# Graph network on one Trainium2 core: the one-hots of the last three passes read a constant in PSUM and one operand in SBUF

**Profile.** One profiled execution on the slowest core, in us unless ns is written; L12 is line 12 of the kernel. 1 busy time (PEld: TensorE's weight loads), 2 busy tenths in 40 slices (PEclk: granted clock), 3 DMA queues, 4 the chain that ended last, 5 costly groups with the idle time before them and its releaser, 6 DMA issues. The chain is left out here.

```text
span 12491.3 us, 170269 instructions
## 1 busy us (share of the span) xinstructions
PE 5616.2 (45%) x40026; PEld 4139.9 (33%) x40027; DVE 4312.5 (35%) x17287; ACT 2396.2 (19%) x7580; POOL 9486.4 (76%) x8348
## 2 busy tenths in 40 slices
PE   5666666555555555532333333333333333333334
PEld 3322233344444444432222222322222232222223
DVE  6666666644444444452111111211111121111111
ACT  3656566422222222220000000000000000000000
POOL 6777777688888888866777777577777767777776
PEclk9999999999999999996555555555555555555555
DMA  5555555445455555541111111111111111111111
GB/s 143 150 148 146 138 139 138 96 61 62 61 62 61 61 61 61 62 74 24 19 19 19 19 19 19 20 19 19 19 19 19 19 22 19 19 19 19 19 19 23
DMA packets 805261, 671.24 MB, mean 54 GB/s; under 512 B 418113, under 2 KB 664067, under 8 KB 802966
## 3 DMA queue, kind: packets, MB, share of 16 engines
q0 software_dynamic: 452736, 234.14, 17.3%
q1 hardware_dynamic: 349897, 430.53, 13.0%
q10 hardware_dynamic: 2588, 6.12, 0.1%
HBM read 562.94 MB, written 107.13 MB: 54 GB/s over the span
## 5 line engine op out<-in xcount | busy, mean ns | idle before, releaser
L780 POOL DMA_INDIRECT edges<-table,rows x4992 | 5094.4, 1021 | 1787.2 <-issue 1398.5
L1144 POOL DMA_INDIRECT sums<-rows,idx x1664 | 2621.5, 1575 | 576.0 <-issue 435.8
L864 PE MATMUL psum_acc<-arena,edges 128*48 128x128 f32 (+1 forms) x4992 | 1122.3, 418 | 2405.8 <-DVE edges L838 2405.8
L535 POOL DMA_INDIRECT rows<-table,idx x1668 | 1709.5, 1025 | 543.8 <-issue 475.2
L864 PE MATMUL psum_exp<-arena,edges 128*48 128x128 f32 (+1 forms) x4992 | 1123.8, 418 | 2173.0 <-DVE edges L838 2173.0
L864 PEld LDWEIGHTS psum_acc<-arena,edges 128*48 128x48 f32 (+1 forms) x4992 | 957.5, 199 | 2569.0 <-DVE edges L838 2526.9
L864 PEld LDWEIGHTS psum_exp<-arena,edges 128*48 128x48 f32 (+1 forms) x4992 | 958.8, 199 | 2338.8 <-DVE edges L838 2296.7
L838 DVE TENSOR_TENSOR edges<-edges,w 128x384 f32<-128x384 f32 x416 | 238.9, 574 | 3532.4 <-DMA edges<-table,rows 3532.4
L795 ACT CAST rows<-srow 128x16 int32 x312 | 63.4, 204 | 6342.1 <-DVE edges L838 6309.4
L1065 PE MATMUL psum_exp<-arena,onet 128*128 x6144 | 432.8, 219 | 1384.7 <-DVE onet L988 1384.5
L1065 PEld LDWEIGHTS psum_exp<-arena,onet 128*128 128x128 bf16 x6144 | 341.3, 116 | 1519.9 <-issue 1496.2
(11 more groups left out here) (195 smaller groups left out, 7790.4 us busy)
## 6 DMA issues: line engine op xcount, KB each, us to landing
drow<-rows_dram SPq DMA_DIRECT2D x832, 128.0 KB
lrow<-in_logit_rows SPq DMA_DIRECT2D x416, 256.0 KB
edges<-table,rows POOLq DMA_INDIRECT x4992, 2.4
srcrow<-rows_dram SPq DMA_DIRECT2D x416, 128.0 KB
hid_dram<-hid SPq DMA_DIRECT2D x416, 96.0 KB
hid<-hid_dram SPq DMA_DIRECT2D x416, 96.0 KB
rows<-table,idx POOLq DMA_INDIRECT x1668
sums<-rows,idx POOLq DMA_INDIRECT x1664, 4.1
```

Source lines behind the costliest of these rows:

```text
L535: pool.indirect_dma_start(out=rows[:, u, 0:width], out_offset=None, in_=src_table, in_offset=bass.IndirectOffsetOnAxis(ap=idx[:, u:u + 1], ...
L780: pool.indirect_dma_start(out=ring[:, u, 0:cols], out_offset=None, in_=src_table, in_offset=bass.IndirectOffsetOnAxis(ap=idx_light[:, u:u ...
L864: last = nc.tensor.matmul(picks[j % HOTS][0:cols, 0:P], ring[:, j * LT + u, 0:cols], hot[:, j % HOTS, u, :], start=(u == 0), stop=(u == LT ...
L1144: pool.indirect_dma_start(out=sums[c], out_offset=bass.IndirectOffsetOnAxis(ap=idx[:, slot:slot + 1], axis=0), in_=rows[:, slot, 0:CS], in ...
```

**Timings so far.**

| what | value |
|---|---|
| median of 3 runs | 12491.12 us (12486.13 to 12498.5) |
| the profiled execution's own time | 12493.05 us |
| its span, first to last instruction | 12491.3 us |
| its mean granted TensorE clock | 0.77 of full speed |

**Task.**

```
h = relu(layernorm(x));  x = x + segment_sum(h[src] * edge_weight, dst)            # layer 0
h = relu(layernorm(x));  x = x + L1(h)     # gate from an MLP on edge_attr, summed by src, then a layernorm
h = relu(layernorm(x));  x = x + elu(segment_sum(h[src] * softmax(e by dst), dst)) # layer 2
h = relu(layernorm(x));  y1 = segment_sum(h[src] * edge_weight, dst)               # layer 3
                         y2 = segment_sum(y1[src] * edge_weight, dst)
                         x = x + (h + y1 + y2) / 3
```

**Patch.** The one-hots are made by another instruction with other operands.

- A constant bank `step` in PSUM holds j - p in partition p and column j (node offset minus partition), written once in the setup.
- `begin` holds for each group its first node plus p, in partition p: one column to a group, on all 128 partitions. It is read as a scalar for each partition.
- The one-hot is then (`step` + `begin`) == `dstf`: `step` from PSUM, `begin` as the scalar, `dstf` as the only tensor operand in SBUF. Its result is the same as before.
- The first nodes are no longer kept in an SBUF tensor of their own (`bases`). Each pass loads them from HBM, once to one partition (`moved`) and once to all partitions (`spread_i`), by two DMAs on SyncE's queue, and VectorE waits for them behind its memset. At the end of a round `begin` is moved on by 128 as `moved` is, behind a wait for the last weighted rows.
- To free a bank, `psum_acc` shrinks to one, and the second of the `picks` moves to `psum_comb[0]`. The two `psum_mlp` banks are now parts of one tensor.

```
--- before.py
+++ after.py
@@ -106,7 +106,6 @@
         lg = sb("lg", [P, TI])
         srow = sb("srow", [P, TI])
         ranges = sb("ranges", [1, NG * 2], i32)
-        bases = sb("bases", [1, NL], i32)
         rounds = sb("rounds", [1, 1], i32)
         ident = sb("ident", [CS, CS])
         node = sb("node", [P, NBW])
@@ -127,6 +126,8 @@
         idx_light = rows_flat[:, 0:LU].bitcast(i32)
         moved = rows_flat[0:1, LU:LU + NL].bitcast(i32)
         counts = rows_flat[0:1, LU + NL:LU + 2 * NL].bitcast(i32)
+        spread_i = rows_flat[:, LU + NL:LU + 2 * NL].bitcast(i32)
+        begin = rows_flat[:, LU + 2 * NL:LU + 3 * NL]
         onehot = sb("onehot", [P, G, P], bf16)
         onet = sb("onet", [P, GW], bf16)
         same = sb("same", [P, 2, G, P], bf16)
@@ -155,9 +156,12 @@
         def ps(name, shape):
             return ctx.enter_context(nc.psum_tensor(name, shape, f32))
 
-        psum_acc = ctx.enter_context(nc.psum_tensor("psum_acc", [P, 2, 512], f32))
+        psum_acc = ctx.enter_context(nc.psum_tensor("psum_acc", [P, 1, 512], f32))
+        psum_step = ps("psum_step", [P, 512])
+        step = psum_step[:, 0:P]
         psum_exp = [ps(f"psum_exp{r}", [P, 512]) for r in range(2)]
-        psum_mlp = [ps(f"psum_mlp{r}", [P, 512]) for r in range(2)]
+        psum_pair = ctx.enter_context(nc.psum_tensor("psum_pair", [P, 2, 512], f32))
+        psum_mlp = [psum_pair[:, r, :] for r in range(2)]
         psum_comb = [ps(f"psum_comb{r}", [P, 512]) for r in range(2)]
 
 
@@ -311,9 +315,8 @@
                     sp.dma_start(bases_dram[k], wk_i[0:QS, 2 * GS + k * GS // 2:2 * GS + (k + 1) * GS // 2]).then_inc(s_rangeout, 16)
                 sp.wait_ge(s_rangeout, 48)
                 sp.dma_start(ranges[0:1, :], ranges_dram.rearrange("q j -> (q j)").unsqueeze(0)).then_inc(s_rangein, 16)
-                sp.dma_start(bases[0:1, :], bases_dram[0].rearrange("q j -> (q j)").unsqueeze(0)).then_inc(s_rangein, 16)
                 sp.dma_start(counts, bases_dram[1].rearrange("q j -> (q j)").unsqueeze(0)).then_inc(s_rangein, 16)
-                sp.wait_ge(s_rangein, 48)
+                sp.wait_ge(s_rangein, 32)
                 sp.wait_ge(s_srowout, 32)
                 sp.wait_ge(s_lg, 16)
 
@@ -420,6 +423,7 @@
                 link(nv.tensor_scalar(ident[:, :], iota[0:CS, 0:CS], node[0:CS, 0:1], None, ALU.is_equal))
                 link(nv.tensor_reduce(out=rounds[:, :], in_=counts, axis=X_AXIS, op=ALU.max))
                 link(nv.tensor_scalar(rounds[:, :], rounds[:, :], 1.0, None, ALU.add))
+                link(nv.tensor_scalar(step, iota[:, 0:P], node[:, 0:1], None, ALU.subtract))
                 link(nv.tensor_scalar(far[:, :], node[:, :], -BIG, None, ALU.mult))
                 nv.tensor_copy(ea[:, GE:2 * GE], psum_mlp[0][0:NEL, 0:GE]).then_inc(s_ea, 1)
                 room = tbl_flat[:, 0:NB // 2 * C].rearrange("p (b c) -> p b c", c=C)
@@ -738,6 +742,7 @@
 
 
         s_moved = sem("s_moved")
+        s_bases = sem("s_bases")
         s_staged = sem("s_staged")
         s_landed_light = [sem(f"s_landed_light{j}") for j in range(LB)]
         s_ready = sem("s_ready")
@@ -749,7 +754,7 @@
         base_regs = [nc.vector.alloc_register(f"light_base{j}") for j in range(LB)]
         late_regs = [nc.vector.alloc_register(f"light_late{j}") for j in range(LAG)]
         moves_reg = nc.vector.alloc_register("light_moves")
-        picks = [psum_acc[:, 0, :], psum_acc[:, 1, :], psum_exp[0][:, :], psum_exp[1][:, :]]
+        picks = [psum_acc[:, 0, :], psum_comb[0][:, :], psum_exp[0][:, :], psum_exp[1][:, :]]
         BATCHES = -(-NB // BATCH)
 
         def light_rounds(eng, order):
@@ -764,6 +769,12 @@
             column = acc_t[0:cols, :]
 
             with nc.Block() as block:
+                @block.sync
+                def _(sp):
+                    first = bases_dram[0].rearrange("q j -> (q j)")
+                    sp.dma_start(moved, first.unsqueeze(0)).then_inc(s_bases, 16)
+                    sp.dma_start(spread_i, first.partition_broadcast(P)).then_inc(s_bases, 16)
+
                 @block.gpsimd
                 def _(pool):
                     times = light_rounds(pool, order)
@@ -805,7 +816,8 @@
                     if before is not None:
                         before(dve)
                     nv.memset(column, 0.0).then_inc(s_clear, 1)
-                    nv.tensor_copy(moved, bases[:, :]).then_inc(s_moved, 1)
+                    dve.wait_ge(s_bases, 32 * (order + 1))
+                    nv.tensor_scalar(begin, spread_i, node[:, 0:1], None, ALU.add).then_inc(s_moved, 1)
                     dve.wait_ge(s_clear, 1)
                     times = light_rounds(dve, order)
                     if order == 0:
@@ -830,10 +842,10 @@
                             base = [dve.snap(r, min_val=0, max_val=NPAD) for r in base_regs]
                             late = [dve.snap(r, min_val=0, max_val=NPAD) for r in late_regs] + base
                             for j in range(LB):
-                                nv.tensor_tensor(hot[:, j % HOTS, :, :],
-                                                 iota[:, ds(base[j], P)].unsqueeze(1).to_broadcast([P, LT, P]),
-                                                 dstf[:, ds(i * LU + j * LT, LT)].unsqueeze(2).to_broadcast([P, LT, P]),
-                                                 ALU.is_equal)
+                                nv.scalar_tensor_tensor(out=hot[:, j % HOTS, :, :], in0=step.unsqueeze(1).to_broadcast([P, LT, P]),
+                                                        scalar=begin[:, ds(i * LB + j, 1)],
+                                                        in1=dstf[:, ds(i * LU + j * LT, LT)].unsqueeze(2).to_broadcast([P, LT, P]),
+                                                        op0=ALU.add, op1=ALU.is_equal)
                                 dve.wait_ge(s_landed_light[j], done * (16 * LT // LB) + 16 * LT)
                                 nv.tensor_tensor(ring[:, j * LT:(j + 1) * LT, 0:cols], ring[:, j * LT:(j + 1) * LT, 0:cols],
                                                  weights[:, ds(i * LU + j * LT, LT)].unsqueeze(2).to_broadcast([P, LT, cols]),
@@ -842,7 +854,9 @@
                             for k in range(LAG):
                                 dve.reg_mov(late_regs[k], base[LB - LAG + k])
                             dve.reg_add(done_reg[dve], done_reg[dve], LB)
-                        nv.tensor_scalar(moved, moved, float(P), float(NPAD), ALU.add, ALU.min).then_inc(s_moved, 1)
+                        dve.wait_ge(s_ready, dve.snap(done_reg[dve]) + LB)
+                        nv.tensor_scalar(moved, moved, float(P), float(NPAD), ALU.add, ALU.min)
+                        nv.tensor_scalar(begin, begin, float(P), None, ALU.add).then_inc(s_moved, 1)
                     dve.reg_add(moves_reg, moves_reg, 1)
                     dve.wait_ge(s_moved, dve.snap(moves_reg))
                     dve.sem_inc(s_seen, 1)
```

11 lines of the change are left out of this document (6 added, 5 removed).

**Predicted.** POOL's back-to-back gathers bound the passes: 12493.05 - 324 (holding) + 0.6 (pass starts) + 0.3 (setup) = 12170 us for the profiled execution, 12168 us for the median; own range 12150 to 12190, 8 in 10 within 12148 to 12215.

**After the run.** Run time went down by 2.7%.

| | before | changed |
|---|---|---|
| median of four runs (us) | 12490.05 (12486.13 to 12498.5) | 12155.42 (12151.27 to 12163.63) |
| ratio, with its 95% interval | 1 | 0.9732 (0.9715 to 0.9749) |
| profiled execution, its span (us) | 12493.05, 12491.3 | 12157.03, 12155.3 |

The change makes the kernel 2.7% faster. The forecast of 12168 us was 13 us too high.

The account below looks back on a forecast made before the run.

Parts of the forecast that it names:

- What bounds: Three passes: POOL alone bounds them, gather behind gather, 1.25 us per gather and 9.98 us per group of eight.
- The holding behind the one-hot: Gathers held by the old one-hot, 0.52 us per one-hot, taken as gone: -324 us, bounds 0 and -324 us.
- the rows chosen for each part: L1015, L970 and L995 beside POOL's scatter: only L970, both operands in SBUF, holds it; so the new one-hot shouldn't.
- The skill's rule: Rival: tensor_tensor holds nobody, the long gathers have another cause at the same moment; 12492 us, 1 in 100.
- The length of the new instruction: New one-hot on VectorE: 1.21 to 1.28 us, taken as 1.25, hidden in an 8.7 us wait per group.
- The start of a pass: DMAs hidden under the memset, which itself holds the first gather; the new instruction may hold it too, +0.6 us in three passes.
- The end of a pass and the setup: Pass end: added wait and 0.3 us instruction hidden before the last sums; setup's new instruction costs 0.2 us, 0.3 with wait.
- What is late next: POOL's 1.25 us per gather, only the product by the weights in the way; its distance to the gathers shouldn't change.
- rival 4: Product by the weights takes over, most groups hold a gather by 0.37 us: 12270 to 12380 us, 5 in 100.

Follow-up runs that it names:

- experiment 5: Changed kernel plus one more one-hot instruction per group (512 elements, same kinds of operands, written to unused space): 12149.55 us, ratio 0.9716.
- Experiment 1: Changed kernel with the constant step in SBUF instead of PSUM, so the one-hot has two SBUF tensor operands: 12541.86 us, ratio 1.0029.
- experiment 2: Changed kernel with the one-hot as a tensor_tensor of step and dstf, without the scalar begin (sums not the reference's): 12148.5 us, ratio 0.9717.
- experiment 4: Kernel before, with the wait for the memset moved ahead of the copy of the first nodes: 12467.96 us, ratio 0.9971.
- experiment 3: Changed kernel with the wait for the memset moved ahead of the instruction that writes begin: 12127.46 us, ratio 0.9695.
- experiment 6: Kernel before plus one more 512-element one-hot instruction per group, both operands in SBUF, ahead of the real one: 12823.12 us profiled, ratio 1.033.

**Why the prediction was right, point by point.**

**What bounds.** POOL alone, gather behind gather, bounds the three passes. The result and experiment 5 show it: the time follows POOL's row, and 0.7 us more on VectorE per group change nothing.

**The holding behind the one-hot** was put at 324 us. The windows lost 340.2 - 14.4 = 325.8 us, 2 of them behind the product. One operand from PSUM and one from SBUF, with a scalar, holds nobody, as the rows chosen for each part had said. Experiment 1 shows that the second SBUF operand was the cause.

The step from these rows to the new one-hot was less safe than it reads, and there I was lucky. A fourth row of the same first part speaks against it, and the prediction didn't read it. L988 is a tensor_scalar like L995, with one tensor and a scalar per partition, both from SBUF:

```profile
2792.23 0.35 DVE L988 TENSOR_SCALAR onet<-drow,node 128x512 bf16<-128x512 uint16 x1 [0.32 <-issue]
2792.33 1.68 POOL L1144 DMA_INDIRECT sums<-rows,idx  x1 [0.30 <-issue]
```

The scatter ends 1.43 us after L988, the distance that it keeps to L970, and it takes 1.68 us, not 1.56. In 23 cases such a scatter takes over 1.60 us. "One tensor and a scalar hold nobody" is true of L995 and of the new one-hot, not of every instruction.

**The skill's rule.** The Trainium skill (SBUF — State Buffer, "Who interferes with whom") says that two SBUF inputs on VectorE contend with a GpSimd instruction that reads SBUF. Experiment 1 agrees, 0.62 us per group. The Trainium skill adds in the same section that tensor_tensor was seen not to stall a DMA from GpSimd. That isn't so here: 1.51 us beside 0.94 us.

**The length of the new instruction.** 1.27 us, inside 1.21 to 1.28; I had taken 1.25. The split was right too: nothing for PSUM, 0.06 us for the scalar and its form (experiment 2). It costs nothing, since nobody waits.

**The start of a pass** is the step that failed. I wrote that the memset "itself holds the first gather" and that the new instruction may hold it as long again, +0.6 us. The copy behind the memset held it (experiment 4). The changed kernel has an instruction there too, but it can be queued only when its DMA has landed (7841.78 in the second pass), and one or two gathers slip through before: the long gathers of the first two starts shrink by 3.8 us in all. Against +0.6 us that is 4.4 of the 13 us missed.

**The end of a pass and the setup.** From the last product of the last pass to the last sum it is 4.41 us in both kernels, so the added wait and instruction are hidden as forecast. The idle time between passes came out 1.2 us shorter in all. The first gather of all starts 2.8 us earlier than before; I find nothing in the change that would do that, and executions of one kernel differ by more. With these, 2 us fewer behind the product and 2 us in the estimate of the holding make up 12 of the 13 us between the forecast for the profiled execution (12170 us) and its time (12157 us).

**What is late next.** The product's distance to the gathers did not shift (2.53 us in the median, before and after), and rival 4 didn't come about. That it is the last thing in the way is only partly so: at the starts of the passes some 30 us were to be had, which the prediction booked under the memset and left alone.

**What to carry to other kernels.**

Where GpSimd issues gathers back to back, look at the distribution of their lengths, not the mean, and set the ends of the long ones against the ends of VectorE's instructions. If they keep a fixed distance (0.82 us here), that instruction holds them. Here its second tensor operand in SBUF did it, and moving that operand to PSUM ended it, though the instruction got longer. Look also at instructions with one tensor operand in SBUF (L988, L808, L820): some hold as well. And an instruction without a wait of its own behind a long one can hold GpSimd through both; a wait that costs VectorE nothing frees it.

**What the runs showed of the hardware.**

- A VectorE instruction that is queued behind a running one can already hold GpSimd's gathers. In the earlier trace rows a gather took 11.98 us, under a memset that by itself lets gathers of 0.94 us through (experiment 3). The Trainium skill (SBUF — State Buffer, "Who interferes with whom") says that the order of issue decides who blocks. Experiments 3 and 4 agree for the instruction behind the memset, and there the order of issue runs ahead of the rows of the profile.
- The row of a memset seems to start late. In the last pass of the changed kernel, timeline:

```profile
9994.35 5.06 DVE L1296 SCALAR_TENSOR_TENSOR nodes<-h,nodes 128x4704 f32<-128x4704 f32 x1
...
10000.53 13.13 POOL L791 DMA_INDIRECT edges<-table,rows  x1 [0.30 <-issue]
10002.11 10.62 DVE L818 MEMSET arena<- 48x12672 f32 x1 [2.70 <-issue]
```

  The gather at 10000.53 is held to the end, though the memset's row starts 1.6 us behind it and L1296 ended at 9999.41. 12672 elements at the 1.04 ns that an element of a one-hot costs would be 13.2 us, not 10.62. Counted back from the row's end, 10012.72, this is 9999.52, 0.1 us behind L1296. At the starts of the other two passes the same count gives 5648.35 and 7838.79, each 0.17 us behind the event that lets VectorE go on (5648.18, 7838.63). The kernel before gives the same three distances. It is an estimate, and no run tested it.
- Between two VectorE instructions with two SBUF operands each, a waiting gather didn't get in in 569 of 624 groups (experiment 6: 2.10 us). Where it did, VectorE had nearly always just stood still.
